# Joined exponentials and maxima added by TensorE in the second attention round

### Which function is being tuned?

```python
x = x + attn_a(layernorm(x))          # 16 heads of 8, softmax over 512 keys     (round A, r == 0)
x = x + ffn(layernorm(x))             # the 256 best tokens only
x = x + attn_b(layernorm(x))          # dense attention + top-102 sparse attention (round B, r == 1)
x = x + ffn(layernorm(x))

# the dense part of attn_b, the stage that the change touches
scores = einsum('bhqd,bhkd->bhqk', q, k) / sqrt(8)
attn   = softmax(scores)
ctx    = einsum('bhqk,bhkd->bqhd', attn, v)
# the sparse part, which runs beside it on ScalarE, VectorE and GpSimd
topv, topi = top_k(softmax(Q @ K.T / sqrt(64)), 102)
```

### What was edited?

In the second round alone (r == 1), ScalarE takes the exponentials of items n and n + 1 in one operation of 1024 columns where n is a multiple of three (ring banks 0 and 1) and both belong to the same unit: 19 such operations in place of 38, while 26 stay single. The tile `pT` is laid out in the order of the items for this. For units 0 to 5 of that round, TensorE turns the maxima with a plain product against the identity and adds the queries in the same bank with a second one, and ScalarE copies the bank to `qp`, ahead of the exponentials of the step after the turn; VectorE's addition is gone there. Units 6 and 7, and the first round, keep the transpose and the addition.

```diff
+TURNED_BY_PE = range(6)
...
-        pT = [sb(f"pT{n}", [P, HG, T, HALF]) for n in range(2)]
+        pT = [sb(f"pT{n}", [P, 2 * PER_UNIT, 2, HALF]) for n in range(2)]
...
                 for i in range(OWN):
-                    if v < UNITS:
-                        last = pe.transpose(max_bank[:, i * P:(i + 1) * P], mpad[v % G][:, i, :], ident[:, :])
+                    at = slice(i * P, (i + 1) * P)
+                    if v < UNITS and r == 1 and v in TURNED_BY_PE:
+                        first, g = unit_of(v)
+                        pe.matmul(max_bank[:, at], mpad[v % G][:, i, :], ident[:, :], start=True, stop=False)
+                        last = pe.matmul(max_bank[:, at], ident[:, :], qm[g][:, first + i * P:first + (i + 1) * P],
+                                         start=False, stop=True)
+                    elif v < UNITS:
+                        last = pe.transpose(max_bank[:, at], mpad[v % G][:, i, :], ident[:, :])
...
-            def exp_item(r, n):
+            def exp_items(r, n, count):
                 u, m = divmod(n, 2 * PER_UNIT)
-                p, c = divmod(m, 2)
-                a, j = p // 2, (1 - p % 2) * 2 + c
-                if u > 1 and m % PER_UNIT == 0:
-                    act.wait_ge(sem("pv_done"), 2 * (UNITS * r + u - 2) + a + 1)
-                act.wait_ge(sem("st_done"), ITEMS * r + n + 1)
-                act.activation(pT[u % 2][:, j, 2 * a:2 * a + 2, :],
-                               st_bank(r, n).rearrange("p (k q) -> p k q", q=HALF), ACT.Exp, scale=SCALE
-                               ).then_inc(sem("exp_done"), 1)
+                for i in range(m, m + count):
+                    if u > 1 and i % PER_UNIT == 0:
+                        act.wait_ge(sem("pv_done"), 2 * (UNITS * r + u - 2) + i // PER_UNIT + 1)
+                act.wait_ge(sem("st_done"), ITEMS * r + n + count)
+                if count == 1:
+                    act.activation(pT[u % 2][:, m, :, :],
+                                   st_bank(r, n).rearrange("p (k q) -> p k q", q=HALF), ACT.Exp, scale=SCALE
+                                   ).then_inc(sem("exp_done"), 1)
+                else:
+                    act.activation(pT[u % 2][:, m:m + 2, :, :],
+                                   low[:, 0:2, :].rearrange("p m (k q) -> p m k q", q=HALF), ACT.Exp, scale=SCALE
+                                   ).then_inc(sem("exp_done"), 2)
+
+            def joined(r, n):
+                return r == 1 and 0 <= n < ITEMS - 1 and n % ST_BANKS == 0 and n % (2 * PER_UNIT) != 2 * PER_UNIT - 1
...
             def core(r, step):
+                if r == 1 and step - 1 in TURN_AT and TURN_AT[step - 1] in TURNED_BY_PE:
+                    v = TURN_AT[step - 1]
+                    act.wait_ge(sem("turned"), TURNS * r + v + 1)
+                    if v > 1:
+                        act.wait_ge(sem("st_done"), ITEMS * r + 2 * PER_UNIT * (v - 1))
+                    if v >= CONTEXT_UNITS:
+                        act.wait_ge(sem("ctx_done"), UNITS * r + v - CONTEXT_UNITS + 1)
+                    act.activation(qp[v % 2][:, :], max_bank, ACT.Copy).then_inc(sem("q_max"), 1)
                 for n in transposed(r, step):
-                    exp_item(r, 2 * n)
-                    exp_item(r, 2 * n + 1)
+                    for item in (2 * n, 2 * n + 1):
+                        if joined(r, item - 1):
+                            exp_items(r, item - 1, 2)
+                        elif not joined(r, item):
+                            exp_items(r, item, 1)
...
-                if v < UNITS:
+                if v < UNITS and not (r == 1 and v in TURNED_BY_PE):
                     at, g = unit_of(v)
                     if v > 1:
                         dve.wait_ge(sem("st_done"), ITEMS * r + 2 * PER_UNIT * (v - 1))
```

More of the change, by code:

```diff
@@ L176, in build @@
         vp = sb("vp", [P, T, H, VW])
-        pT = [sb(f"pT{n}", [P, HG, T, HALF]) for n in range(2)]
-        hT = pT[0][:, 0:2, :, :].rearrange("p a (b c) q -> p (a b) (c q)", c=2)
+        pT = [sb(f"pT{n}", [P, 2 * PER_UNIT, 2, HALF]) for n in range(2)]
+        hT = pT[0][:, 0:FT, :, :].rearrange("p m k q -> p m (k q)")
         oT = [sb(f"oT{n}", [P, HALF]) for n in range(2)]
@@ L674, in values @@
                         last = pe.matmul(pv[VW * j:VW * (j + 1), 0:HALF], vp[:, c, HG * g + j, :],
-                                         pT[u % 2][:, j, c, :], start=(c == 0), stop=(c == T - 1))
+                                         pT[u % 2][:, c // 2 * HG + (j + 2) % HG, c % 2, :], start=(c == 0), stop=(c == T - 1))
                 last.then_inc(sem("pv_done"), 1)
```

### What did one profiled run look like?

How to read it: one execution, slowest core, us unless ns; L and a number is a source line. 1 busy time by engine, 2 the same in 40 slices (tenths; PEclk the granted TensorE clock), 3 DMA queues, 4 the chain that set the end, 5 groups by cost and what they waited for, 6 DMA issues and landing times.

```text
span 227.3 us, 4811 instructions; the slowest of 8 cores (225.8 to 227.3 us)
## 1 busy us (share of the span) xinstructions
PE 213.9 (94%) x1761; PEld 126.2 (56%) x1761; DVE 179.1 (79%) x385; ACT 149.1 (66%) x338; POOL 76.5 (34%) x218
## 2 busy tenths in 40 slices
PE   7899999999999999899998999999999998599984
PEld 2436565566565458552454454565555545587654
DVE  6488867776676077848999999999999798495866
ACT  2412665665567644467999999999999966214522
POOL 5200002300000031212455665655566459622330
PEclk9999999999999999999999999999999999969999
DMA  6940000000000000000000000000000000000000
GB/s 89 226 161 3 0 0 3 4 0 1 3 3 0 0 3 0 0 0 3 3 0 4 0 0 3 0 3 0 6 0 0 4 0 3 0 0 0 3 0 25
DMA packets 1399, 3.14 MB, mean 14 GB/s; under 512 B 352, under 2 KB 992, under 8 KB 1376
## 3 DMA queue, kind: packets, MB, share of 16 engines
q1 hardware_dynamic: 1232, 2.77, 5.4%
q10 hardware_dynamic: 144, 0.07, 0.1%
HBM read 2.70 MB, written 0.13 MB: 12 GB/s over the span
## 4 chain that ended last, share of the span: by engine, by line
PE 69%; DVE 20%; POOL 6%; issue 3%; DMA 1%; ACT 1%; DVEq 0%
PE low L632 18%; PE sbank L603 14%; PE pv L674 12%; PE sbank L562 7%; DVE mpad L1019 4%; DVE W L1043 2%; POOL tied L496 2%; PE pv L655 2%; POOL left_tie L498 2%; PE low L726 2%; DVE junk L1180 2%; DVE top L1045 1%; PE low L562 1%; DMA x<-in_x 1%; PE low L745 1%
## 5 line engine op out<-in xcount | busy, mean ns | idle before, releaser
L1019 DVE TENSOR_REDUCE mpad<-sbank 128x2 f32<-128x1024 f32 x64 | 77.7, 1219 | 15.7 <-PE sbank L603 15.2
L848 ACT ACTIVATE pT<-low 128x512 f32<-128x512 f32 x122 | 66.5, 598 | 31.0 <-PE low L632 30.7
L632 PE MATMUL low<-qp,kx 32*128 32x256 f32 x488 | 77.9, 400 | 0.0
L603 PE MATMUL sbank<-kx,qm 32*128 32x512 f32 x256 | 72.1, 639 | 0.0
L632 PEld LDWEIGHTS low<-qp,kx 32*128 32x128 f32 x488 | 50.9, 184 | 14.2 <-ACT pT L848 6.8
L899 ACT ACTIVATE junk<-E,cand 128x512 bf16<-128x512 f32 x62 | 44.5, 726 | 0.2
L562 PE MATMUL sbank<-warm 128*128 128x512 bf16 x124 | 36.3, 398 | 2.2 <-POOL warm L437 1.4
L674 PE MATMUL pv<-pT,vp 128*32 128x256 f32 x512 | 33.8, 385 | 0.6 <-DVE ctxt L992 0.6
L603 PEld LDWEIGHTS sbank<-kx,qm 32*128 32x128 f32 x256 | 19.2, 182 | 14.2 <-issue 13.5
L562 PEld LDWEIGHTS sbank<-warm 128*128 128x128 bf16 x124 | 10.8, 102 | 21.3 <-issue 12.8
L674 PEld LDWEIGHTS pv<-pT,vp 128*32 128x32 f32 x512 | 13.5, 109 | 16.4 <-issue 9.3
(11 more groups left out here) (215 smaller groups left out, 270.1 us busy)
## 6 DMA issues: line engine op xcount, KB each, us to landing
w_B<-in_B SPq DMA_DIRECT2D x1, 896.0 KB, 11.3
row_pack<-in_rows SPq DMA_DIRECT2D x1, 704.0 KB, 8.3
w_A<-in_A SPq DMA_DIRECT2D x1, 576.0 KB, 10.2
x<-in_x SPq DMA_DIRECT2D x2, 128.0 KB, 2.9
w_first<-in_first SPq DMA_DIRECT2D x1, 206.0 KB, 5.1
out<-x_out SPq DMA_DIRECT2D x1, 64.0 KB, 1.6
out<-x_out ACTq DMA_DIRECT2D x1, 64.0 KB, 1.6
colp<-in_colp SPq DMA_DIRECT2D x1, 0.5 KB, 11.4
```

Source lines behind the costliest of these rows:

```text
L603: last = pe.matmul(sbank[n % 2][:, c, :], qm[g][lines, tokens], kx[K_OF[g]][lines, :], start=True, stop=True)
L632: last = pe.matmul(st_bank(r, item)[:, kt % 2 * HALF:(kt % 2 + 1) * HALF], kx[K_OF[g]][lines, kt * P:(kt + 1) * P], qp[u % 2][lines, :], s ...
L848: act.activation(pT[u % 2][:, j, 2 * a:2 * a + 2, :], st_bank(r, n).rearrange("p (k q) -> p k q", q=HALF), ACT.Exp, scale=SCALE).then_inc( ...
L1019: dve.tensor_reduce(lines[:, p % 2 * 2:p % 2 * 2 + 2, ONES_AT[g]], sbank[step % 2][:, :, :], AX.X, ALU.max, negate=True).then_inc(sem("max ...
```

### What were the times without the change?

| | |
|---|---|
| time, median of 3 runs | 228.78 us (228.5 to 231.09) |
| the profiled execution's own time | 229.01 us |
| its span, slowest core | 227.3 us |
| TensorE busy (its products) | 213.9 us, 94% |
| VectorE busy | 179.1 us, 79% |
| ScalarE busy | 149.1 us, 66% |
| GpSimd busy | 76.5 us, 34% |
| granted TensorE clock, by core | 0.992 to 1.0 |

### Did it help?

New time over old: 1.0414, so slower.

The kernel with the change took 238.81 us (median of 5 runs) against 228.9 us before: a ratio of 1.0414, with a 95% interval of 1.034 to 1.0488. It is slower, by about 9.9 us, and outside the predicted range of 227.5 to 235.0 us. The ratio is taken from four runs of each kernel; the fifth of each (265.64 and 249.32 us) fell into a slower state and is left out. The profiled execution took 238.41 us, its span 236.5 us.

A forecast was written before the change was run, and what follows sets the result against it. The prediction took TensorE as the pace, with VectorE and ScalarE just behind; only TensorE's added products counted, 228.8 + 3.0 = 231.8 us, with 227.5 to 235.0 us in 8 of 10 cases.

The forecast's parts named there:

- TensorE's queue sets the pace: Second round's dense attention: TensorE busy 20.00 of 20 us, its own queue about 99 parts in 100 of the chain.
- VectorE's relief is worth nothing: Second round: six VectorE additions of 0.41 us removed, 2.5 us in all, off the chain, so worth little by itself.
- The rival, VectorE as the true pace: Second round: TensorE's modelled ends hide waits for the maxima; six additions fewer give 226.3 us; no separate chance given.
- The price of TensorE's own work: Turns of six units: four products, 0.85 to 1.0 us, replace transposes of 0.37; about 0.5 more each, 3.0 us.
- the copy that waits behind ScalarE's sign tests: ScalarE's queue, second round: the copy of the maxima's bank stands behind sign tests; no size put beside it.
- joined exponentials that free two banks of three late: Score ring, second round: two of three banks are freed late, so next transposed scores may wait; no size given.
- TensorE's longer unit gives some of it back: Second round: TensorE's longer unit offsets some waiting from the copy and late banks; no size given.
- ScalarE for up to 1.2 us lighter: ScalarE, second round: joining saves at most 3.6 us, six copies put 2.4 back; up to 1.2 us lighter, off the chain.

### Why was the prediction wrong?

**That TensorE's queue sets the pace and VectorE's relief is worth nothing: right in the main.** Six units had their maxima turned and added by TensorE in both of two kernels with all exponentials single; the stretch of the later units took 66.87 us when ScalarE copied the maxima's bank and 66.83 us when VectorE copied it itself, 0.4 us a unit dearer for VectorE. The rival, VectorE as the true pace and 226.3 us, did not come. But TensorE's queue held waits that the chain doesn't name: part of the longer turns fell into them.

**The price of TensorE's own work: the total near, its term too small.** Six turns by products in place of transposes were put at 0.5 us each, 3.0 us. The timeline has 0.72 us for each, 4.3 us in all: the four products took 1.00 us up to the next instruction, at the upper end of the estimate, but the transposes took 0.28 us by that measure, and the 0.37 us that they were compared with count to the end of their last record. With them alone, and VectorE copying, the kernel took 231.38 us against 229.01 us: 2.4 us, as the rest fell into waits that the stage had before. The prediction said that TensorE's longer unit gives some of the waiting back, but put no number beside it. That 3.0 came near to 2.4 is two errors that partly cancel.

**The step that failed: nothing was put down for the copy that waits behind ScalarE's sign tests and for joined exponentials that free two banks of three late.** The prediction named both and put nothing beside them, with the one reason that TensorE's longer unit gives some of it back; what came back, with single exponentials, was 1.0 us around unit 1's turn and 0.33 to 0.51 us in each of units 2 to 4, less than the longer turns themselves cost, and it can't help unit 0, where the copy stands ahead of all units. The prediction also held ScalarE for up to 1.2 us lighter. (It ended 1.3 us heavier, 150.4 against 149.1 us: two single exponentials in a row already overlapped and took 1.08 us, so a joined one of 1.02 saved 0.06, 1.1 us for 19, and the six copies took 0.37 us each, 2.2 us.) The two waits cost about three quarters of the loss.

- *The copy of unit 0, the main single cause.* ScalarE reached it 3.0 us after the maxima were in the bank (111.9 and 114.88 us), behind a row of sign tests; VectorE's addition used to start 0.8 us after them (110.98 and 111.80 us), behind one reduction. TensorE's next job needed that bank and sat idle for 2.14 us; on six of the eight cores its granted clock then fell, on the slowest to 0.50, 1.2 GHz, which took 1.1 to 1.7 us more. With unit 0 turned and added as before, and all else of the change kept, the kernel took 233.8 us in place of 238.81: 5.0 us of the 9.9, some 0.6 of it being unit 0's products. The Trainium skill, "PSUM — Partial Sum Buffer", Engine vs sequencer instructions, says that ScalarE's and VectorE's queues are strict FIFO; the trace agrees, the copy's input was ready at about 111.9 us and it ran at 114.88 in its place in the queue. The Trainium skill, "TensorE: Matmul & The Clock Gate", What's actually happening, says that idle time throttles TensorE's clock; the trace agrees, with 0.87 and 0.50 granted behind the gap, and shows too that two cores in the same execution kept theirs behind the same gap, with a start shorter by 1.1 to 1.7 us. In later units, with single exponentials, the copies cost nothing that shows; with joined ones they were not measured apart from the products.
- *The joined exponentials.* Alone they made the kernel 232.45 us against 229.01, 3.4 us. The operation is as short as forecast, 1.02 us against two of 0.60, but it saved ScalarE only half a microsecond over the span (148.6 against 149.1 us), and it waits for two items and holds two of three banks to its end. ScalarE's waits for TensorE from 118 to 180 us grew from 2.0 to 4.4 us, and TensorE lost the overlap of the transposed with the plain scores in some steps: of two such steps, each 3.19 us before, one took 3.46 and one 3.78.

The parts add up within the stage, from the last queries written to the reciprocal of the sixth unit. There the products alone cost 2.2 us, moving the copy from VectorE to ScalarE 3.8 us more on a core whose clock fell (2.2 us on one that kept it), and joining alone 2.7 us: 8.7 us, where the whole change lost 8.8. Joining cost 0.3 us more behind the stage. By the times of the whole kernels, each that of whichever core was slowest, the parts are 2.4, 3.1 (234.47 less 231.38 us) and 3.4 us, 8.9 in all of the 9.9 measured; where the last microsecond lies is not settled. Nor is it settled how the joined form's cost divides between starting late and releasing late: with only the 11 pairs that TensorE writes in one step joined the kernel took 0.5% longer, with only the 8 pairs that straddle two steps 0.6%, with all 19 joined 1.7%.

### What carries over to other kernels?

Moving a short operation to an engine that has time is priced by when its turn comes in that engine's queue (3.0 us here), not by its duration (0.36 us): look in the timeline at what stands ahead of it at every place where it will run, and first where the pipeline is still filling and something else needs the same bank. Joining two operations over a ring of three buffers saved the consumer little here (0.06 us each) and took slack from the producer; if the producer sets the pace, keep them single, or try a wider ring first (none was run here). A forecast total that comes near can hide two wrong terms: compare each term with the timeline. When a change moves work onto an engine off the chain, put a price on each wait it names, even a rough one, since a zero there is the term most often missing.

### What did the runs show of the hardware?

- Reading 1024 columns across two PSUM banks in one ScalarE exponential took 1.02 us, against 0.60 for 512. Two single ones in a row took 1.08, as the second starts before the first ends, so joining saved only 0.06 us each time.
- A turn of two 128x128 tiles took 0.28 us by transposes, from its start to that of the next instruction, and 1.00 us by four float32 products (eight records; the last three products 0.22 to 0.23 us each).
- The same 2.14 us of idle TensorE (2.16 on one core) was followed by a granted clock of 0.50 on some cores and 1.00 on others of the same execution, a difference of 1.1 to 1.7 us at the start of the stage.
